# Step-size projection on four row groups of TensorE, in a fused attention, expert and state-space kernel

## What was changed

The x projection gets 112 weight columns in place of 48, so that the 16 step rows come out four times, on partitions 0, 32, 64 and 96, with B behind the first and C behind the second. The step-size weights are laid out in the same four groups of partitions, so that each chunk's product reads rows of its own group. The weights are brought in by seven loads and two, in place of one each, and B and C are stored by two transfers.

```diff
+    RG = P // DC
+    XW = 3 * RG + R
-        xdb = sb(s, "xdb", [XD, L])
+        xdb = sb(s, "xdb", [XW, L])
-        xpT = sb(s, "xpT", [P, DC, XD])
-        dtpT = sb(s, "dtpT", [R, DI])
+        xpT = sb(s, "xpT", [P, DC, XW])
+        dtpT = sb(s, "dtpT", [P, P])
-            ([nat_xp[:, c * P:(c + 1) * P] for c in range(DC)], XD, P, xpT[:].rearrange("p c x -> p (c x)")),
-            ([nat_dtp[:, c, :] for c in range(DC)], P, R, dtpT[:]),
+            ([nat_xp[:, c * P:(c + 1) * P] for c in range(DC)], XW, P, xpT[:].rearrange("p c x -> p (c x)")),
+            ([nat_dtp[:].rearrange("p c i r -> p (c i r)")], P, P, dtpT[:]),
-        NAT_LOADS, SMALL_LOADS = 3, 11
+        NAT_LOADS, SMALL_LOADS = 3, 18
-                sp.dma_start(nat_xp[:], xp_w).then_inc(small_loaded, DMA)
-                sp.dma_start(nat_dtp[:], dtp_w.rearrange("(c p) r -> p c r", p=P)).then_inc(small_loaded, DMA)
+                for g, r0 in enumerate((0, R, 0, R + NS, 0, 0, 0)):
+                    sp.dma_start(nat_xp[g * R:(g + 1) * R, :], xp_w[r0:r0 + R, :]).then_inc(small_loaded, DMA)
+                for i in range(2):
+                    sp.dma_start(nat_dtp[:, :, i, :], dtp_w.rearrange("(c p) r -> p c r", p=P)).then_inc(small_loaded, DMA)
-                sp.dma_start(bc_dram[ds(b, 1)].rearrange("b n l -> (b n) l"), xdb[R:XD, :]).then_inc(bc_stored, DMA)
+                for i in range(2):
+                    sp.dma_start(bc_dram[ds(b, 1), i * NS:(i + 1) * NS].rearrange("b n l -> (b n) l"),
+                                 xdb[i * RG + R:(i + 1) * RG, :]).then_inc(bc_stored, DMA)
-                act.copy(xdb[:], PS[0][0:XD, :]).then_inc(xd_copied, 1)
+                act.copy(xdb[:], PS[0][0:XW, :]).then_inc(xd_copied, 1)
                 for c in range(DC):
-                    ins = pe.matmul(PS[0][0:XD, :], xpT[:, c, :], U[:, c, :], start=(c == 0), stop=(c == DC - 1))
+                    ins = pe.matmul(PS[0][0:XW, :], xpT[:, c, :], U[:, c, :], start=(c == 0), stop=(c == DC - 1))
                 ins.then_inc(xd_ready, 1)
                 pe.wait_ge(xd_copied, b + 1)
                 for c in range(DC):
-                    pe.matmul(PS[c][:], dtpT[:, c * P:(c + 1) * P], xdb[0:R, :],
+                    pe.matmul(PS[c][:], dtpT[c * RG:c * RG + R, :], xdb[c * RG:c * RG + R, :],
                               start=True, stop=True).then_inc(dtp_ready, 1)
```

More of the change, by code:

```diff
@@ L80, in place @@
         return u // (UB // 2), u // HP % DC, u // (UB // 2) * HP + u % HP
-    assert DI == DM == L and SLOT_TILES == (B - 1) * NS and F == 2 * FH and TAPS == 4 and E == NS
+    assert DC == 4 and 2 * R == 2 * NS == RG and DI == DM == L and SLOT_TILES == (B - 1) * NS and F == 2 * FH and TAPS == 4 and E == NS
     def dram(name, shape):
@@ L162, in build_program @@
         nat_in = sb(w, "nat_in", [P, DC, C])
-        nat_xp = sb(w, "nat_xp", [XD, DI])
-        nat_dtp = sb(w, "nat_dtp", [P, DC, R])
+        nat_xp = sb(w, "nat_xp", [XW, DI])
+        nat_dtp = sb(w, "nat_dtp", [P, DC, 2, R])
         nat_g2 = sb(w, "nat_g2", [E2, DM])
@@ L552, in load_down @@
                 sp.dma_start(WD[j % 2][:], down_w[ds(e, 1)].rearrange("e (p k) d -> (e p) k d", p=FH)).then_inc(wd_loaded[j % 2], DMA)
-            sp.wait_ge(bc_stored, B * DMA + DMA)
+            sp.wait_ge(bc_stored, B * 2 * DMA + DMA)
             sp.wait_ge(u_spilled, B * DMA + DMA)
@@ L707, in _ @@
             pool.wait_ge(xn1_stored, B * DMA + DMA)
-            pool.wait_ge(bc_stored, B * DMA + DMA)
+            pool.wait_ge(bc_stored, B * 2 * DMA + DMA)
             pool.wait_ge(dt_ready, B)
@@ L857, in sequence_act @@
                 act.wait_ge(xd_ready, b + 1)
-                act.wait_ge(bc_stored, b * DMA + DMA)
-                act.copy(xdb[:], PS[0][0:XD, :]).then_inc(xd_copied, 1)
+                act.wait_ge(bc_stored, b * (2 * DMA) + DMA)
+                act.copy(xdb[:], PS[0][0:XW, :]).then_inc(xd_copied, 1)
                 for t in range(T):
@@ L1169, in _ @@
             dve.wait_ge(xn1_stored, B * DMA + DMA)
-            dve.wait_ge(bc_stored, B * DMA + DMA)
+            dve.wait_ge(bc_stored, B * 2 * DMA + DMA)
             for t in range(NT):
```

## The program it belongs to

```python
x = jnp.einsum('bld,ed->bel', hidden_states, in_proj_w)
xc = jax.lax.conv_general_dilated(x, conv_w, ..., feature_group_count=d_inner)
x = silu(xc + conv_b[None, :, None])
x_dbl = jnp.einsum('bdl,ed->bel', x, x_proj_w)
dt_low, Bm, Cm = jnp.split(x_dbl, [dt_rank, dt_rank + d_state], axis=1)   # 16, 16, 16 rows
dt = jnp.einsum('brl,dr->bdl', dt_low, dt_proj_w)
dt = jax.nn.softplus(dt + dt_proj_b[None, :, None])
```

## The kernel as it stood

| | |
|---|---|
| median of the runs | 1596.34 us |
| span of the profiled execution | 1594.7 us |
| TensorE matmul busy | 1391.5 us (87%) |
| VectorE busy | 936.9 us (59%) |
| x projection, one pass (32 in all) | 592 ns |
| step-size product, one pass (32 in all) | 587 ns |
| granted TensorE clock, first seven slices of 40 (39.9 us each), in tenths | 9 8 9 8 8 9 5 |

### Its profile

One profiled execution on the slowest core, in us unless ns is written; L12 is line 12 of the kernel. 1 busy time (PEld: TensorE's weight loads), 2 busy tenths in 40 slices (PEclk: granted clock), 3 DMA queues, 4 the chain that ended last, 5 costly groups with the idle time before them and its releaser, 6 DMA issues.

```text
span 1594.7 us, 18873 instructions
## 1 busy us (share of the span) xinstructions
PE 1391.5 (87%) x6080; PEld 1030.4 (65%) x6080; DVE 936.9 (59%) x1186; ACT 709.8 (45%) x1303; POOL 784.0 (49%) x607
## 2 busy tenths in 40 slices
PE   6988983588899989897166999999999999999998
PEld 3535532566666656664166787878787887878786
DVE  2677767999999999998683224241414224241413
ACT  4445433266766776665143333333333333333332
POOL 0000000788888988885631445444544545444442
PEclk9898895699999999999555999999999999999999
DMA  3202214477977987863655900010000100010000
GB/s 105 108 26 81 107 53 165 158 240 257 315 257 234 319 269 264 281 198 125 218 198 203 364 14 0 0 66 1 14 0 13 52 13 0 0 53 0 0 0 26
DMA packets 78202, 191.29 MB, mean 120 GB/s; under 512 B 10856, under 2 KB 15752, under 8 KB 77120
## 3 DMA queue, kind: packets, MB, share of 16 engines
q1 hardware_dynamic: 64832, 157.03, 29.3%
q0 software_dynamic: 6400, 20.98, 4.1%
q10 hardware_dynamic: 6912, 12.59, 2.2%
HBM read 152.55 MB, written 38.01 MB: 119 GB/s over the span
## 4 chain that ended last, share of the span: by engine, by line
PE 58%; DVE 22%; issue 10%; ACT 4%; POOL 3%; DMA 3%; ACTq 0%; SPq 0%; DVEq 0%; POOLq 0%
PE decay L1675 22%; PE bank L1664 21%; DVE decay L1247 11%; DVE S L1256 4%; PE bank L1474 2%; PE decay L1430 2%; PE bank L1437 1%; DVE XH L1114 1%; PE bank L1494 1%; PE bank L1534 1%; PE decay L1484 1%; PE bank L1619 1%; POOL Y L767 1%; PE bank L1561 1%; PE decay L1480 1%
## 5 line engine op out<-in xcount | busy, mean ns | idle before, releaser
L1387 DVE CAST HFH<-HF 128x512 fp32r<-128x512 f32 x128 | 59.0, 461 | 496.7 <-ACT HF L1045 496.7
L815 POOL TENSOR_TENSOR W2L<-W2R,W2H 128x512 fp32r<-128x512 f32 x128 | 172.5, 1347 | 348.2 <-ACT W2H L1040 348.2
L728 POOL TENSOR_TENSOR S<-DTU,Bb 128x1024 f32<-128x1024 f32 x128 | 304.7, 2401 | 25.1 <-DVE row_hot L1229 21.7
L1247 DVE TENSOR_TENSOR_SCAN decay<-decay,S 128x1024 f32<-128x1024 f32 x128 | 292.9, 2288 | 0.5 <-ACT decay L892 0.5
L1664 PE MATMUL bank<-XSH,W1H 128*128 128x512 f32 x512 | 202.9, 396 | 4.2 <-POOL W1L L811 4.2
L1675 PE MATMUL decay<-W2H,HFH 128*128 128x512 f32 x512 | 200.4, 391 | 5.3 <-DVE HFL L1389 5.3
L1664 PE MATMUL bank<-XSH,W1L 128*128 128x512 f32 x512 | 203.0, 396 | 0.0
L1664 PE MATMUL bank<-XSL,W1H 128*128 128x512 f32 x512 | 202.3, 395 | 0.0
L1675 PE MATMUL decay<-W2L,HFH 128*128 128x512 f32 x512 | 199.9, 390 | 0.0
L1675 PE MATMUL decay<-W2H,HFL 128*128 128x512 f32 x512 | 199.7, 390 | 0.0
L811 POOL TENSOR_TENSOR W1L<-W1R,W1H 128x512 fp32r<-128x512 f32 x128 | 171.1, 1337 | 49.6 <-ACT W1H L1031 49.6
(11 more groups left out here) (212 smaller groups left out, 2102.3 us busy)
## 6 DMA issues: line engine op xcount, KB each, us to landing
WGU<-in_L_ffn_gate_w SPq DMA_DIRECT2D x48, 384.0 KB, 3.8
WGU<-in_L_ffn_up_w SPq DMA_DIRECT2D x48, 384.0 KB, 5.1
WD<-in_L_ffn_down_w SPq DMA_DIRECT2D x48, 384.0 KB, 4.9
Bb<-bc_rows SPq DMA_DIRECT2D x32, 512.0 KB, 7.9
Cb<-bc_rows SPq DMA_DIRECT2D x32, 512.0 KB, 9.7
expert_rows<-YT ACTq DMA_DIRECT2D x48, 256.0 KB, 4.2
W1R<-in_L_ffn_w SPq DMA_DIRECT2D x6, 1024.0 KB, 13.9
W2R<-in_L_ffn_w SPq DMA_DIRECT2D x6, 1024.0 KB, 14.1
```

The lines of the kernel that those rows point to most:

```text
L728: pool.tensor_tensor(S[u % NP][:], DTU[:, ds(b, 1), c, :].to_broadcast([P, PAIR, L]), Bb[j][:], ALU.mult).then_inc(dbu_ready, 1)
L815: pool.tensor_tensor(W2L[f % 2][:], W2R[:, ds(e, 1), f, :].rearrange("p e d -> p (e d)"), W2H[f % 2][:].bitcast(F32), ALU.subtract).then_i ...
L1247: dve.tensor_tensor_scan(flat, flat, S[u % NP][:].rearrange("p i l -> p (i l)"), 0.0, ALU.mult, ALU.add).then_inc(scan_done, 1)
```

## Timing with the edit

About level: a run takes 0.21% less time than it did.

The changed kernel takes 1592.07 us (median of 20 runs, 1585.68 to 1594.14), the kernel before, timed beside it, 1595.02 us (20 runs, 1588.29 to 1599.74). The medians differ by 2.95 us. The ratio taken over all the runs is 0.9979, with a 95% interval of 0.9969 to 0.9989: 0.21% or 3.3 us faster (0.0021 x 1595), with 1.8 to 4.9 us inside the interval. Single executions of one kernel spread over 8 to 11 us, so a pair of profiles says where time moved, and the repeated timing says how much.

What follows compares the result with a forecast made beforehand. First-stage waits were taken to run through TensorE. A 5.5 us gain, less 1.2 us at the start, plus 0.3 us from setup, made 4.6 us at best; 3.8 us was taken, giving 1592.5 us, range 1590.0 to 1597.8 us.

Steps and rivals of the forecast that it cites:

- main cause: First stage, four sequences: step-size products on four row groups overlap, shortening TensorE's chain of waits; gain 5.5 us in all.
- That the overlap would happen, in 1 to 2 us: Step-size products of each sequence: the block of eight passes takes 1 to 2 us in place of 3.7.
- That VectorE's normalised rows cap the gain at 0.9 us a sequence: Transposes after the products also wait for VectorE's normalised rows, finished at 182.87 us in the third sequence: 0.9 us gain.
- The 2.8 us in the first sequence: First sequence's products: they ended at 68.97 us, the normalised rows are ready at 66.1 us, so 2.8 us is gained.
- The 1.2 us that the added loads would cost at the start: Kernel start: seven more loads delay the last small load's data to about 20.7 us, against 19.47 needed; costs 1.2 us.
- The 0.3 us that shorter copies in the setup would give back: Setup at the kernel's start: shorter copies give back 0.3 us against the cost of the added loads.
- That the wider x projection costs nothing: x projection in the first stage: it moves the same 512 columns per pass, so widening it costs nothing more.
- 0.8 us more had been taken off for the first block: First sequence's products: gain taken as 3.8 us, not 4.6 us at best, as the slow passes may not repeat.

## Looking back

### Why the prediction was right, and which of its terms were not

The forecast was 1592.5 us, 3.8 us less than the 1596.34 us that three runs of the kernel before had given. The kernel measured 1592.07 us. Beside it the kernel before took 1595.02 us in 20 runs, and the ratio over all runs is 0.9979, 0.21% or 3.3 us less (1.8 to 4.9 us in the interval). The direction and the main cause were right. Whether the gain is over 0.2%, which the forecast gave 0.53, the interval does not settle. Four terms of the sum were mis-sized, in opposite directions.

**The main cause.** With the four products on four row groups they overlap: a block takes 1.14 us in place of 3.70 us, and the transposes behind it start 2.9 us after the first product in place of 3.6 us. With everything of the change left in, but all products on one row group, the kernel took 1594.89 us beside 1595.28 us before (ratio 1.000, 0.9983 to 1.0016), and the blocks took 3.70 us again. The gain is therefore that of the overlap.

**That the overlap would happen, in 1 to 2 us:** right. It took 1.14 us with four groups and 1.99 us with two.

**That VectorE's normalised rows cap the gain at 0.9 us a sequence:** right in mechanism, a little less in size. After the change TensorE waits 1.70 to 1.77 us for those rows in each sequence. With the products on two row groups, whose block is 0.85 us longer, the wait shrank to 0.92 us, the transposes started at the same point and the kernel took 1591.45 us beside 1591.51 us with four. The forecast let the transposes start in the moment in which the rows are finished. In the trace they start 0.14 us later (182.99 us, after rows that end at 180.94 + 1.91 = 182.85 us), and that is most of the missing 0.2 us. The transposes start 0.7 to 0.8 us earlier than before, which in four sequences makes about 3 us, if all of it arrives at the end. That is close to the measured 3.3 us.

**The 2.8 us in the first sequence:** mis-sized. The forecast read the 5.59 us of the first block as what that block costs (its own figures, 68.97 less 66.1 us, give 2.9 us). But from about 65 us to its end at 68.97 us that block ran at the lower of TensorE's two clocks, 1.2 in place of 2.4 GHz. The kernel before, from 64 to 65 and from 65 to 68 us (the granted clock stands behind the bracket):

```profile
64.00:65.00 1.00, 1.00 (x4) 1.00 0.80 188
65.00:68.00 3.00, 3.00 (x5) 0.51 1.04 402
```

With the products on one row group and the clock at full, the first block took 3.69 us:

```profile
63.35:67.00 3.65, 3.65 (x9) 1.00 0.97 310
```

At the full clock the gain there is the 0.7 us of the other sequences, 2.1 us less than the term. The kernel before has one trace, so how often the lower clock falls into this block is not known. In two traces of the changed kernel the granted clock from 66 to 67 us was 1.00 and 0.50.

**The 1.2 us that the added loads would cost at the start:** mis-sized. The forecast took half a microsecond for each added issue on top of all that was there, and 2.5 us from issue to landing, for which it gave no row. Each added load did take 0.42 to 0.51 us to issue. But what stood beside them changed too. The single load of the x-projection weights had held the queue for 3.62 us, the seven in its place hold it for 5.76 us, and some of the loads behind them were issued faster (the gate weights in 0.45 us in place of 1.34 us, one bias in 0.51 us in place of 1.45 us). So the last small load left 0.57 us later in the first trace and 1.2 to 1.4 us later in the other three with these loads, not 3.5 us, and in none of the four did the transposes wait for it. In these four traces (the changed kernel twice, one and two row groups) the first input projection started at 20.98 to 21.88 us, against 21.30 us before: between 0.3 us gained and 0.6 us lost.

**The 0.3 us that shorter copies in the setup would give back:** not there. ScalarE's copy of the step-size weights shrank from 0.57 to 0.27 us, but that of the x-projection weights, now 112 columns wide, grew from 0.32 to 0.54 us. From the first transpose of the x-projection weights to the first input projection it took 1.94 us after (19.04 to 20.98 us) and 1.83 us before (19.47 to 21.30 us).

**That the wider x projection costs nothing:** right. A pass took 592 ns with 48 columns and with 112.

The errors cancel. Too much gain stood in the first sequence (2.1 us), in the other three (0.5 us) and in the setup (0.3 us), 2.9 us together. Too much cost stood in the loads (1.2 us), and 0.8 us more had been taken off for the first block. That the forecast of 3.8 us came so near to 3.3 us is in part luck.

**What stays open.** In each of the three traces with overlapping products, one of the three intervals between sequences took 54.9 to 55.0 us at a granted clock of 0.94, where its others took 57.7 to 58.6 us at 0.85 to 0.88. In the two traces without overlap all six took 58.2 to 58.5 us at 0.88. The interval of 54.95 us had about 7 us at the lower clock (54.95 x 0.06 x 2), one of 57.70 us about 14 us: an estimate from the mean clock, which is enough to explain its 2.7 us. The timed gain does not ask for these 2.7 to 3.7 us on top of the four times 0.7 to 0.8 us: in the first pair of traces 1.3 us was given back before the first product, where the clock was 0.92 in place of 0.96. The spans of single traces also differ by more than the medians. With two row groups the traced execution was 6.8 us shorter than with one (1586.8 and 1593.6 us), where the medians differ by 3.4 us, and it was the fastest of its 12. Whether the idle 1.8 us on TensorE shifts the stretches at the lower clock for good, or three traces happened to fall so, was not settled, and with it how much of the 3.3 us is the clock's.

### What to carry to other kernels

Several products with few contraction rows, put on different row groups with their inputs copied to the matching partitions, ran side by side here: four took 1.14 us in place of 3.70 us. Making the copies by wider weight columns was free, as a pass took 592 ns with 48 and with 112 columns. Before building it, look up what the next instruction waits for besides the products: here 0.7 to 0.8 of the 2.56 us saved came through, and two row groups were worth as much as four (1591.45 and 1591.51 us). If a block runs slower in one repetition than in its sisters, look at the granted clock of that stretch: where it is lower, as it was here, the excess belongs in the range of a forecast and not in its sum.

### What the runs showed of the hardware

On one row group the second pass of a float32 product starts 0.53 us after the first one of the block, and each pass behind it 0.43 us after the last. With four row groups the passes of different products lie side by side: four start within 0.02 us, the next four 0.53 us later, and eight passes end 1.14 us after the first began.

All eight weight loads were done 0.31 us after the first started, and none waited for a running product. The Trainium skill, page "TensorE: Matmul & The Clock Gate", section "The mechanism", says that a weight load overlaps products in flight only where its row group differs. The trace agrees for different row groups. It differs for a single one: with all products on one row group each weight load from the second on also lies inside a running pass (the third from 180.68 to 180.86 us, in a pass that started at 180.68 us), but they come one to a pass, 0.43 us apart.

The stretches at the lower clock fell elsewhere in each execution, also in two executions of the same kernel. In the two traces of the changed kernel the granted clock was 0.50 and 0.82 from 44 to 48 us, and 0.67 and 0.50 from 185 to 195 us. The interval from the products of the first sequence to those of the second took 57.70 us in one and 58.55 us in the other, a difference as large as what the change gives to a sequence.
